# Folding the context into Wq and Wo, and a softmax head by head on ScalarE, in the attention stage of a decoder kernel

**Trace summary.** One profiled execution on the slowest core, in us unless ns is written; L12 is line 12 of the kernel. 1 busy time (PEld: TensorE's weight loads), 2 busy tenths in 40 slices (PEclk: granted clock), 3 DMA queues, 4 the chain that ended last, 5 costly groups with the idle time before them and its releaser, 6 DMA issues. The chain is left out here.

```text
span 2839.7 us, 59139 instructions
## 1 busy us (share of the span) xinstructions
PE 2633.7 (93%) x18775; PEld 1742.1 (61%) x18836; DVE 2213.0 (78%) x4641; ACT 1725.4 (61%) x2330; POOL 927.2 (33%) x1153
## 2 busy tenths in 40 slices
PE   3999999999999999999999999938999999999974
PEld 1665666566566566566566566527667667666642
DVE  7886887887887787788688688644888878878875
ACT  6664665565566466466466466452777767767753
POOL 1221211221222222122122122102566656656654
PEclk7999999999999999999999999959999999999997
DMA  7000100100100100100100010070000000000000
GB/s 247 23 30 27 50 22 27 50 22 30 53 23 30 46 23 22 61 23 22 54 23 29 27 35 22 34 281 15 13 24 24 16 24 24 16 24 24 16 12 15
DMA packets 47540, 112.45 MB, mean 40 GB/s; under 512 B 5344, under 2 KB 5984, under 8 KB 46432
## 3 DMA queue, kind: packets, MB, share of 16 engines
q1 hardware_dynamic: 47328, 109.65, 11.3%
HBM read 92.60 MB, written 17.04 MB: 39 GB/s over the span
## 5 line engine op out<-in xcount | busy, mean ns | idle before, releaser
L722 DVE SCALAR_TENSOR_TENSOR m_xbc<-m_raw,m_cw,m_xbc 128x512 f32<-128x512 f32 x960 | 704.6, 748 | 125.3 <-ACT m_xbc L565 71.6
L152 PE MATMUL m_pj<-m_xhi,m_whi 128*128 128x512 f16 x1280 | 488.2, 381 | 16.4 <-DVE m_wlo L701 15.4
L152 PE MATMUL m_pj<-m_xlo,m_whi 128*128 128x512 f16 x1280 | 487.7, 381 | 0.0
L152 PE MATMUL m_pj<-m_xhi,m_wlo 128*128 128x512 f16 x1280 | 487.6, 381 | 0.0
L564 ACT ACTIVATE m_raw<-m_pj 128x512 f32<-128x512 f32 x320 | 191.3, 598 | 272.2 <-PE m_pj L152 271.7
L281 POOL COPY m_tails<-m_raw 128x3 f32 (+1 forms) x320 | 125.1, 391 | 634.2 <-ACT m_xbc L565 628.5
L571 ACT ACTIVATE m_xbc<-m_xbc 128x512 f32<-128x512 f32 x320 | 202.1, 632 | 177.4 <-DVE m_xbc L722 176.8
L565 ACT ACTIVATE m_xbc<-m_pj,m_cb,m_cw 128x512 f32<-128x512 f32 x320 | 247.9, 775 | 0.0
L152 PEld LDWEIGHTS m_pj<-m_xhi,m_whi 128*128 (+1 forms) x1280 | 132.1, 103 | 142.7 <-DVE m_wlo L701 15.8
L152 PEld LDWEIGHTS m_pj<-m_xhi,m_wlo 128*128 (+1 forms) x1280 | 125.8, 98 | 153.0 <-issue 3.3
L152 PEld LDWEIGHTS m_pj<-m_xlo,m_whi 128*128 (+1 forms) x1280 | 125.9, 98 | 125.8 <-issue 2.8
(11 more groups left out here) (266 smaller groups left out, 6320.5 us busy)
## 6 DMA issues: line engine op xcount, KB each, us to landing
m_cumB<-cums SPq DMA_DIRECT2D x64, 512.0 KB, 3.7
m_xin<-in_x SPq DMA_DIRECT2D x8, 1024.0 KB, 6.2
m_decG<-in_x SPq DMA_DIRECT2D x8, 1024.0 KB, 5.4
a_big<-x SPq DMA_DIRECT2D x32, 256.0 KB, 2.7
out<-a_ob SPq DMA_DIRECT2D x32, 256.0 KB, 2.0
m_ybuf<-in_winT SPq DMA_DIRECT2D x6, 1024.0 KB, 5.5
m_xbc<-in_winT SPq DMA_DIRECT2D x6, 1024.0 KB, 5.8
a_big<-in_w1T SPq DMA_DIRECT2D x2, 2048.0 KB, 20.1
```

The source lines that it names most:

```text
L152: mm = eng.matmul(out, a(k), b(k), start=(k == 0 and a is (xhi_ if swap else whi_) and b is (whi_ if swap else xhi_)), stop=(k == n - 1 an ...
L722: dve.scalar_tensor_tensor(out=acc, in0=raw[slot][:, k:k + T], scalar=cw[:, bass.ds(ch, 1), k], in1=acc, op0=ALU.mult, op1=ALU.add).then_i ...
```

**Old kernel.**

- Median of three runs: 2838.97 us
- Span of the profiled execution: 2839.7 us
- TensorE busy in the span: 2633.7 us (93%)
- VectorE / ScalarE / GpSimd busy: 2213.0 / 1725.4 / 927.2 us
- First Wq matmul of the turns, last one: 1916.5 us, 2699.8 us
- 2300 to 2500 us (full turns): TensorE, VectorE, ScalarE, GpSimd busy: 196.17, 165.69, 144.87, 120.85 us
- Granted TensorE clock in 2300 to 2500 us: 1.00
- 1875 to 1905 us (setup): ScalarE busy: 27.85 us

**Computes.**

```python
scale = HEAD_DIM ** (-0.5)                 # 16 heads of 64
qh = (q @ Wq)...  ; kh = (kv @ Wk)... ; vh = (kv @ Wv)...
scores = jnp.einsum('bhnd,bhmd->bhnm', qh, kh) * scale
attn = jax.nn.softmax(scores, axis=-1)     # over 77 context rows
out = jnp.einsum('bhnm,bhmd->bhnd', attn, vh)
out = out.transpose(0, 2, 1, 3).reshape(B, N, INNER)
return out @ Wo + bo                       # then residual, layernorm, bitlinear w1, gelu, layernorm, bitlinear w2
```

**Patch.** The keys are multiplied into Wq and the values into Wo once per sequence, in the setup: M = Wq·K (512 x 1232) and VO = V·Wo (1232 x 512, with the bias as one more row), both cut into two float16 parts. In a turn the scores are x·M and the output is P·VO. The softmax subtracts the maximum through the bias of sixteen Exp instructions, one per head, which read PSUM and leave the sums in the accumulator. The probabilities are transposed in ten tiles of 128 rather than sixteen of 77. The turns are written out, not looped; the rows stay in eight slots of SBUF. Cut to its core:

```diff
+# setup, TensorE: K and V strips, Wq transposed, M, VO
+            for k in range(KD):
+                for g, (j0, nj) in enumerate(GROUPS):
+                    for j in range(nj):
+                        for s in range(2):
+                            mm = pe.matmul(dst[s][:, j * B * M_CTX:(j + 1) * B * M_CTX], wqT[s * HD:(s + 1) * HD, j0 + j, k * P:(k + 1) * P],
+                                           KT[s * HD:(s + 1) * HD, j0 + j].rearrange("p b m -> p (b m)"), start=True, stop=True)
...
+            for b in range(B):
+                for t in range(NT):
+                    for j in mine:
+                        mm = pe.matmul(dst[:, :], VS[:, b, at:at + P], wo[:, j, :], start=(j == mine[0]), stop=(j == mine[-1] and t < NT - 1))
...
+# setup, SyncE: w2 behind w1
+            for i in range(2):
+                sp.wait_ge(S["wdone"], i + 1)
+                sp.dma_start(staged[i].rearrange("p (k n) -> p k n", n=DM), w2_src[...]).then_inc(S[f"w2_in{i}"], 16)
...
 # a turn, TensorE
-                    for j in range(PAIRS):
-                        mm = pe.matmul(bank[j // PER_BANK][:, o:o + PW], qT[:, j, :], KB[:, b, j, :], start=True, stop=True)
-                    mm.then_inc(S["sc_full"], 1)
...
-                        for gr in (2 * half_turn, 2 * half_turn + 1):
-                            for i in range(4):
-                                tr = pe.transpose(bank[3 + gr % 2][0:M_CTX, i * P:(i + 1) * P], pr[:, cc % 2, h * M_CTX:(h + 1) * M_CTX], ident[:, :])
+                        else:
+                            pe.wait_ge(S["ptlo"], c2 * 3 + 1)
+                        for g in ((0, 1), (2,))[part]:
+                            for i in range(nt):
+                                tr = pe.transpose(bank[3 + at][:, i * P:(i + 1) * P], pr[:, c2 % 2, t * P:(t + 1) * P], ident[:, :])
...
-                        pe.wait_ge(S["p_sub"], m * 3)
+                        pe.wait_ge(S["p_exp"], m * 3)
                     for k in range(KD):
-                        tr = pe.transpose(bank[2][:, k * P:(k + 1) * P], xa[:, cc % 2, k * P:(k + 1) * P], ident[:, :])
+                        tr = pe.transpose(bank[2][:, k * P:(k + 1) * P], x[:, m % SLOTS, k * P:(k + 1) * P], ident[:, :])
...
-                                mm = pe.matmul(bank[3 + gr][s * HD:(s + 1) * HD, j * P:(j + 1) * P], V[0:M_CTX, b, h * HD:(h + 1) * HD],
-                                               PT[0:M_CTX, h, :], start=True, stop=True)
...
-                            mm = split_matmul(pe, bank[gr][:, i * P:(i + 1) * P],
-                                              lambda k: wqhi[:, k, j * P:(j + 1) * P], lambda k: wqlo[:, k, j * P:(j + 1) * P],
-                                              lambda k: xhi[:, k, :], lambda k: xlo[:, k, :], KD)
+                    for h0, nh in HEADS_OF:
+                        mm = split_matmul(pe, bank[h0 // 6][:, 0:nh * M_CTX], lambda k: xhi[:, k, :], lambda k: xlo[:, k, :],
+                                          lambda k: mhi[:, k, b, cols], lambda k: mlo[:, k, b, cols], KD)
+                    mm.then_inc(S["sc_full"], 1)
...
-                    split_matmul(pe, bank[7][:, :], lambda k: ohi[:, k, :], lambda k: olo[:, k, :],
-                                 lambda k: wohi[:, k, :], lambda k: wolo[:, k, :], KI).then_inc(S["wo_full"], 1)
+                    split_matmul(pe, bank[7][:, :], lambda t: pthi[:, t, :], lambda t: ptlo[:, t, :],
+                                 lambda t: vhi[:, b, t, :], lambda t: vlo[:, b, t, :], NT).then_inc(S["wo_full"], 1)
 # a turn, ScalarE
-                    act.activation(pr[:, (cc - 1) % 2, :], pr[:, (cc - 1) % 2, :], ACT.Exp, scale=SCALE).then_inc(S["p_exp"], 1)
+                if live(m, 2):
+                    probs_hi(m - 2, 0)
+                    probs_hi(m - 2, 1)
+                if live(m, 1):
+                    act.wait_ge(S["pstep"], (m - 1) * 5 + 4)
+                    for gr, (h0, nh) in enumerate(HEADS_OF):
+                        for h in range(h0, h0 + nh):
+                            ins = act.activation(pr[:, (m - 1) % 2, h * M_CTX:(h + 1) * M_CTX], bank[gr][:, (h - h0) * M_CTX:(h - h0 + 1) * M_CTX],
+                                                 ACT.Exp, scale=SCALE / CSCALE, bias=nhm[:, h:h + 1], accum_out=hs[:, h:h + 1])
+                        ins.then_inc(S["p_exp"], 1)
+                if live(m, 2):
+                    probs_hi(m - 2, 2)
...
 # a turn, VectorE
+                    dve.tensor_scalar(nhm[:, :], hm[:, :], -SCALE / CSCALE, None, ALU.mult).then_inc(S["pstep"], 1)
+                if attended:
+                    probs_lo(m - 2, 0)
+                    probs_lo(m - 2, 1)
...
-                        dve.tensor_tensor(part[...], src, hm[...].broadcast_to([P, nh, M_CTX]), ALU.subtract).then_inc(S["p_sub"], 1)
+                if attended:
+                    probs_lo(m - 2, 2)
                 if gelued:
                     hidden(2)
                     hidden(3)
...
-                        dve.tensor_tensor(olo[...], bank[3 + gr][:, :], ohi[...], ALU.subtract).then_inc(S["olo"], 1)
...
-                    dve.tensor_reduce(hs[:, :], part.rearrange("p (h m) -> p h m", h=H), AX.X, ALU.add).then_inc(S["pstep"], 1)
```

More of the change, by code:

```diff
@@ L1006 @@
 KF = DF // P
-PW = 2 * M_CTX
-PER_BANK = 3
+CW = H * M_CTX
+NT = -(-CW // P)
+PRW = NT * P
+ONE = CW
+GROUPS = ((0, 3), (3, 3), (6, 2))
 SCALE = HD ** -0.5
+CSCALE = 64.0
+PSCALE = 256.0
 MAGIC = 1.5 * 2.0 ** 23
@@ L1013, with strip_starts @@
 LAST = 6
+SLOTS = 8
+HEADS_OF = ((0, 6), (6, 6), (12, 4))
+PROBS = ((0, 4, 0), (4, 4, 1), (8, 2, 0))
+def strip_starts():
+    starts = [0]
+    for j in range(1, PAIRS):
+        edge = j * 2 * M_CTX
+        left = edge % P
+        starts.append(starts[-1] + 2 * M_CTX + max(left, P - left))
+    return starts
+STRIP = strip_starts()
+STRIPS = STRIP[-1] + 2 * M_CTX + P
 def attention_ffn(nc, x1_d, ctxT_d, wq_d, wk_d, wv_d, wo_d, bo_d, g1_d, n1_d, w1T_d, b1_d, g2_d, n2_d, w2T_d, b2_d, out_d, B, NB):
@@ L1038, in attention_ffn @@
-        V = sb("V", [P, B, DI])
-        big = sb("big", [P, 16800])
+        big = sb("big", [P, 16384])
         half_w = KD * DF // 2
[L1041 to L1045, removed]
@@ new lines, in attention_ffn @@
+        wo = big[:, 4096:8192].rearrange("p (j n) -> p j n", j=PAIRS)
+        staged = [big[:, 2 * half_w + i * half_w:2 * half_w + (i + 1) * half_w] for i in range(2)]
+        x = big[:, 0:4096].rearrange("p (c n) -> p c n", c=SLOTS)
+        h1 = big[:, 4096:8192].rearrange("p (c n) -> p c n", c=2)
+        pr = big[:, 8192:10752].rearrange("p (c n) -> p c n", c=2)
+        hx = big[:, 10752:11264]
+        ob = big[:, 11264:11776]
+        pthi = big[:, 11776:12416].bitcast(F16).rearrange("p (k t) -> p k t", k=NT)
@@ L1057, in attention_ffn @@
         wv = wkv[:, 2048:4096].rearrange("p (k n) -> p k n", k=KC)
[L1058 to L1067, removed]
+        g1, n1, b2 = (sb(n, [P, DM]) for n in ("g1", "n1", "b2"))
+        rows = sb("rows", [P, 3, DF])
+        b1, g2, n2 = (rows[:, n, :] for n in range(3))
+        ctxT = g1[:, 0:KC * B * M_CTX].rearrange("p (b k m) -> p b k m", k=KC, b=B)
+        KT = b1[:, 0:PAIRS * B * M_CTX].rearrange("p (j b m) -> p j b m", j=PAIRS, b=B)
+        bo_row = b1[0:1, 1280:1280 + DM]
+        one_hot = b1[0:1, 1800:1800 + P]
+        VS = rows[:, 1:3, 0:STRIPS]
         ident = sb("ident", [P, P])
@@ L1095, in split_matmul, with pairs_of, fused_of, kv_puts @@
             return mm
[L1097 to L1118, removed]
+        def pairs_of(t):
+            return [j for j in range(PAIRS) if j * 2 * M_CTX < (t + 1) * P and (j + 1) * 2 * M_CTX > t * P]
+        def fused_of(unit, dst):
+            k, rest = divmod(unit, len(GROUPS) * 2)
+            g, s = divmod(rest, 2)
+            j0, nj = GROUPS[g]
+            return dst[:, k, :, :].rearrange("p b (j s m) -> p j s b m", j=PAIRS, s=2)[:, j0:j0 + nj, s]
+        def kv_puts(unit):
+            return unit + 1 if unit < len(GROUPS) else len(GROUPS) + sum(V_PUTS[:unit - len(GROUPS) + 1])
         block = ctx.enter_context(nc.Block())
@@ L1137, in _ @@
+            for dst, src in ((b1, b1_d), (g2, g2_d), (n2, n2_d)):
                 sp.dma_start(dst[:, :], src.partition_broadcast(P)).then_inc(S["rows_in"], 16)
[L1138 to L1147, removed]
@@ L1160, in _, with load @@
-            turns(sp, turn)
-            for s in range(2):
-                sp.wait_ge(S[f"stored{s}"], 16 * NCH // 2)
+            def load(ch):
+                if ch >= 2:
+                    sp.wait_ge(S["xT"], ch - 1)
+                if ch >= SLOTS:
+                    sp.wait_ge(S["fst_"], (ch - SLOTS) * CH["fst_"] + 1)
+                sp.dma_start(x[:, ch % SLOTS, :], x1_d[ch * P:(ch + 1) * P, :]).then_inc(S[f"x_in{ch % 2}"], 16)
+            load(0)
+            load(1)
+            for m in range(NCH + LAST):
+                if live(m, 0) and m + 2 < NCH:
+                    load(m + 2)
+                if live(m, 6):
```

(237 more changed lines are left out.)

315 lines of the change are left out of this document (123 added, 192 removed).

**Forecast.** The prediction took a chain of waits across engines, about 30.4 us a turn, as the bound: 119 us more for full turns and filling, 50 more for setup, about 10 less from unrolling, sum about 2995 us, range 2900 to 3065.

**After the run.** The kernel now needs 12.6% more time.

The changed kernel takes 3197.67 us (3194.8 to 3198.37, four runs) against 2839.28 us before (2837.94 to 2840.09, four runs). The ratio is 1.1258, 95% interval 1.1242 to 1.1274: slower by 358 us. The profiled execution spans 3195.8 us.

What follows compares the result with a forecast made beforehand.

Steps and rivals of the forecast that it cites:

- VectorE's tail and maxima (6.4): In a turn, VectorE's work on the chain after the Wo matmuls, up to the exponentials: 6.4 us.
- TensorE's part: In a turn, scores, w2 and Wo matmuls on TensorE, as a piece of the chain: 16 us.
- the exponentials at 5.5: In a turn, the sixteen Exp instructions on ScalarE as a piece of the chain: 5.5 us.
- the way back to the scores at 3.4: In a turn, the piece of the chain from the exponentials back to the score matmuls: 3.4 us.
- The chain grows: In a turn, one Exp of 1.24 us becomes sixteen, 4 to 7 us, before bank 2 can take the next transposes.
- TensorE's work falls: In a turn, TensorE's matmuls and transposes, removed against added, come to about 2.7 us less net.
- About 30.4 us: Length of a full turn: chain pieces of 31 us less 0.9 for overcounting; 4 us more than before.
- 50 more before the first turn: In the setup, fusing weights in float32, 44 casts and w2 loading only behind w1 cost 50 us more.
- Unrolling saves about 10: At the loop's ends, writing the turns out saves about 10 us.
- The case against: Exponentials hide, TensorE stays the limit: 32 turns save 86 us, setup costs 50, unrolling saves 10; about 2793 us; faster: 0.07.

**Why the prediction had the direction right and the size wrong.**

2995 us was predicted (the terms as written add to 2998), in a range of 2900 to 3065, and 3197.67 was measured. Slower was right, and most of the terms of a turn held. One did not: VectorE's part between the Wo matmuls and the exponentials was put at 6.4 us and took 12.4, because it was priced without GpSimd.

The main cause of what was measured beyond the forecast is a collision of VectorE with GpSimd. The change put GpSimd's addition of b2 to VectorE's normalised row one turn later, so that GpSimd no longer waits for that row and starts its two passes of 4.5 us over the hidden tile at once. The prediction does not mention this move. VectorE's normalisation of that row, 0.55 us before, starts 0.07 us behind the first pass and stands until it ends, 4.7 us; the new negation of the maxima then stands in the second pass, 2.7 us. Both lie on the chain that ends last, and what they take beyond 0.55 and 0.17 us is 6.7 us of a turn of 36.9. With a wait that holds the passes back until the row is written the changed kernel took 3085.77 us, 112 us less; with the maxima read from PSUM as well it took 3045.01 us, 153 us less. The kernel before, with nothing but that addition moved, took 2999.38 us: 159 us more.

The Trainium skill, in "SBUF — State Buffer", section "Who interferes with whom", states that VectorE and GpSimd share a pair of SBUF ports, that tensor_scalar can contend for it when its operands allow, and that whichever issues second is blocked for the whole instruction of the first. The traces agree: the blocked instructions end 0.28 and 0.03 us behind the pass. In "VectorE: DVE Perf Modes", section "Mode 2×_2P — use both read ports for one tensor", it keeps the mode that uses both read ports for one tensor to operands in SBUF. The traces agree: the negation took 0.17 us from PSUM against 2.7 us from SBUF. Which mode an instruction ran in no row here shows.

Point by point:

- "VectorE's tail and maxima (6.4)", VectorE's work from the end of the Wo matmuls to the exponentials: this is the step that failed. It priced the work by the durations of the kernel before, with no regard to what GpSimd does meanwhile. It took 12.4 us, of which the normalisation and the negation take 7.5 where they take 0.7 with no collision. The other terms of the same sum held: TensorE's part was put at 16 us and took 16.4, the exponentials at 5.5 and took 5.0, the way back to the scores at 3.4 and took 3.1.
- "The chain grows", that is, the sixteen exponentials lengthen the chain of a turn, although TensorE's work falls: right. They follow each other every 0.30 us. With three in place of sixteen (one per PSUM bank, so that the maximum and the sum of each head are left out), and no collisions, the kernel took 2919.16 us, 126 us less than with sixteen.
- "About 30.4 us" a turn: with the collisions gone the shortest full turns take about 30.16 us, but the mean is 32.1, so the forecast of the turn would have been short by 1.7 us even then. The prediction kept the clock of the kernel before. TensorE now idles in the turn, its granted clock falls to 0.50 for a time, and in most turns the score matmuls begin at that level (0.59 us each instead of 0.36).
- "50 more before the first turn": 32. "Unrolling saves about 10": not measured apart. Two turns of the kernel before, eight apart and taken for the loop's ends, lasted 31.89 and 30.68 us instead of 25.85, 10.9 us more together.
- The case against, TensorE staying the limit at 2793 us, did not come: TensorE was busy for 144 us of 200 after, where it had been 196.

So 358 us are, in the order in which they were taken out, 153 for the two collisions, 126 for thirteen more exponentials a turn with the clock that hung on them, and 79 left. By the trace of the kernel with three exponentials and no collisions, setup is 30 us of the rest, and the stretch from the first score matmul to the last takes 832.5 us, 49 more than from the first Wq matmul to the last before. What makes these turns longer was not tried. The shares depend on the order, since part of what the first removal saved went again in a lower clock, which no run took apart from the rest.

**What to carry to other kernels.**

Where one engine's wait disappears, look at what it does in that time instead, and which instruction of another engine now runs beside it; a wait that looks useless may be keeping two engines apart. Price an instruction on the chain by its neighbours, too: a GpSimd pass of some microseconds may hold a VectorE tensor_scalar on SBUF for its whole length, and reading one operand from PSUM, or one semaphore, was enough to part them here. And a chain that gets longer through small instructions can also cost by the clock that TensorE loses while it waits, as in the turns of 33.04 us here.

**What the runs showed of the hardware that was not expected.**

- A VectorE tensor_scalar of 16 columns took 2.74 us beside a GpSimd pass with its source in SBUF, and 0.17 us beside such a pass with its source in PSUM.
- Exponentials of 77 columns with a read of the accumulator follow each other every 0.30 us, though the two instructions' durations add to 0.61 (362 and 244 ns): they overlap.
- The score matmul of 462 columns took 0.36 us at the full clock and 0.59 at the lower level; without collisions part of the low stretch moved from the w1 matmuls into the scores.
